# Two of three channel units displaced in SBUF from their plain rows, at a column read into a register, in place of a second fetch

## The chip, the cores and the metric

The kernel runs on 1 core of one Trainium2 chip. The metric is the device time in microseconds (us) of that core; lower is better. A profiled execution is one run of its own; its span is the time from its first to its last instruction.

## The reference, cut to what matters

x is float32 [16, 384, 32, 32]; the offset input is [48, 2], one pair for each group of 8 channels. Both normalisations take the mean and variance over groups of 12 channels.

```python
def _displace(x, offset):                 # 48 offsets, 8 channels (bind) each
    off_px = offset * 64.0
    off_int = round(off_px)               # whole pixels
    sub = off_px - off_int                # rest: a 3x3 Gaussian's centre
    iy = arange(h)[None, :] - dy[:, None] # dy, dx: off_int per channel
    ix = arange(w)[None, :] - dx[:, None]
    shifted = x[:, ch, clip(iy), clip(ix)] * (iy, ix inside the picture)
    return depthwise_conv3x3(shifted, gaussian(sub))   # padding SAME
def _hadamard(x):                         # over channels: pad 384 to 512, H/sqrt(512), cut to 384
    ...
x = x + _displace(_gn(x), offset)
x = x + _hadamard(_gn(x))
```

## The kernel before, in words

The 16 pictures are four quarters of four; the padded input holds, for each quarter and channel, four pictures of 1024 pixels in a row (`x_pad`). A picture's 384 channels are three tiles of 128 partitions in `ring`, which has 10 places. The first quarter's statistics and displacement make the start-up; then four windows of four pictures follow, each with the Hadamard products of quarter w and, beside them, the displacement of quarter w + 1.

Only slots (groups of 8 channels) whose displaced picture can be seen are worked on. Nine are kept in a fixed path (`FAST`), as three units: units 0 and 1 have four slots each, 32 partitions a slot (8 channels by 4 pictures) and 1024 columns; unit 2 has one slot, laid out as four bands of 256 columns. A unit g = 3q + u goes this way: `fetch` brings its rows twice from `x_pad`, once from the slot's own place into `plain`, once from a displaced place (`at[k][1]`) into `shifted`; ScalarE's `centre` (L629 to L633) applies the normalisation in place over all 128 partitions; TensorE turns 128x128 blocks (`transposes`, L786; the matmuls are L784); VectorE's `mask` (L1201, the operation is L1192, for bands L1197) zeroes what lies outside the picture; TensorE convolves (L803, bands L812); VectorE's `add` (L1215 to L1227) adds the result to `plain` and takes its statistics; GpSimd writes the new rows to DRAM (`leave`, L508 and L511), and when all three units are out, six indirect DMAs gather them into `ring` (L518). Slots beyond nine take a loop that does not run for this input.

The order of the work is written out by hand for every engine. SP issues in this order: three small inputs, loads 0 to 5 of `ring` (L415), then 18 reads of a register (L470, L471), `fetch(0, 1)` (shifted) and `fetch(0, 0)` (plain) (L432), loads 6 to 9, the shifted rows of units 0 and 1 of quarter 1; after the first gathers the shifted bands and the plain rows of quarter 1. In window w, picture j = 2: stores, the wait for the gathers of quarter w + 1 (`rows_back`, L438), a load, the shifted fetch of quarter w + 2; picture 3: a load, stores (L445), the plain fetch. A load waits for the stores of the picture that had its place. ScalarE's order in the start-up is the statistics (L617, L620) of pictures 0 to 3, the units' square root (L626), `centre` of three units, statistics of 4 to 7, the second square root, weights, `high` (L681). In a window it is `high`, `result_c` (L668), the square root, `centre` of three units, statistics and `high`, `result_c`. VectorE's start-up is the selection of slots, `slot_parameters` (L1023 to L1052), statistics (L1130), `means`, `spread_means`, `unit_moments`, `unit_scales` (L1185, L1186), `group_columns`, `index_rows`, `mask(0)`, `keep_moments`, `mask(1)`, statistics of picture 4, `add(0)`, `mask(2)`, `add(1)`, `add(2)`, the moments, the second scale (L1336), statistics of 5 to 7, `means(1)`. TensorE's is the sums (L764), transposes 0 and 1, convolution 0, transposes 2, convolutions 1 and 2, sums, then the products (L882 tile a, L889 tile b, L902 tile c).

A picture's product in a window waits for its gather and, over ScalarE's `high` and VectorE's `low` (L1358), for its parts; `result` (L1366) adds to `ring`.

## Time and profile before

| | us |
|---|---|
| median of 3 runs | 261.33 |
| lowest, highest | 260.29, 266.34 |
| profiled execution, own time | 262.19 |
| its span | 260.4 |
| TensorE busy (matmul) | 174.4 (67%) |
| VectorE busy | 176.3 (68%) |
| ScalarE busy | 120.2 (46%) |
| GpSimd busy | 75.1 (29%) |

In the rows, PE is TensorE's matmul, PEld its weight load, DVE VectorE, ACT ScalarE, POOL GpSimd, SP SyncE, which issues most DMAs; SPq and PEq are their instruction queues. Times are us from the span's start unless marked ns. Busy shares are averages over stages with different limits: which wait ends last is read stage by stage. 70.72 MB are moved by DMA.

### The profile page before, as it was taken

What the parts mean: (1) busy time and instruction counts of PE and PEld (TensorE: products, weight loads), DVE (VectorE), ACT (ScalarE), POOL (GpSimd) and SP (SyncE); (2) the same over time, 40 slices, a digit from 0 to 9 for tenths busy, and PEclk for the clock granted to TensorE, in tenths of its full rate; (3) what the DMA queues carried; (4) which work ended last, traced back from release to release, by engine and by line L of the source; (5) the groups of instructions that cost most, each with busy time, mean ns of one, the idle gap of its engine ahead of it and who ended that gap; (6) DMA issues with size and microseconds to landing.
All of it is one profiled execution on the core that took longest, in us unless ns stands there. A gap on an engine that the chain in (4) does not pass through costs nothing.

```text
span 260.4 us, 3923 instructions
## 1 busy us (share of the span) xinstructions
PE 174.4 (67%) x1228; PEld 91.1 (35%) x1228; DVE 176.3 (68%) x420; ACT 120.2 (46%) x172; POOL 75.1 (29%) x102
## 2 busy tenths in 40 slices
PE   1300169200699999667599996495399997899842
PEld 1300047100253755323247553132146554333310
DVE  2867659858656688834967887543867887286962
ACT  2577167860306972864339738731352111623200
POOL 0596071307600003483000021691000035940000
PEclk9999999955599999987979999859679998699995
DMA  6999999999466795269999799479994546826553
GB/s 202 384 416 410 332 245 379 412 391 210 132 182 249 223 381 215 100 209 329 347 333 358 277 342 418 138 240 273 358 317 159 227 192 204 302 86 246 242 242 161
DMA packets 23626, 70.72 MB, mean 272 GB/s; under 512 B 5952, under 2 KB 6976, under 8 KB 23024
## 3 DMA queue, kind: packets, MB, share of 16 engines
q1 hardware_dynamic: 18480, 60.96, 66.5%
q0 software_dynamic: 5120, 9.45, 11.3%
q8 instruction: 11, 0.18, 0.3%
q14 instruction: 15, 0.12, 0.1%
HBM read 60.95 MB, written 29.88 MB: 349 GB/s over the span
## 4 chain that ended last, share of the span: by engine, by line
PE 44%; DMA 21%; DVE 16%; issue 8%; SPq 4%; ACT 3%; POOL 2%; POOLq 0%; ACTq 0%; DVEq 0%
PE ps L902 16%; PE ps L882 8%; PE ps L889 8%; DMA ring<-x_rows,index 7%; DVE ring L1366 6%; PE ps L803 6%; DMA x_rows<-plain 5%; DMA shifted<-x_pad 4%; DMA ring<-x_pad 4%; PE ps L784 3%; DVE halves L1130 2%; POOL x_rows L511 2%; SPq L470 2%; SPq L471 1%; DVE plain L1222 1%
## 5 line engine op out<-in xcount | busy, mean ns | idle before, releaser
L1366 DVE SCALAR_TENSOR_TENSOR ring<-ps,out_bias,ring 128x1024 f32<-128x1024 f32 x35 | 44.6, 1280 | 19.2 <-PE ps L889 9.8
L617 ACT ACTIVATE junk<-ring 128x1024 f32<-128x1024 f32 x27 | 30.8, 1142 | 25.0 <-DMA ring<-x_pad 23.8
L882 PE MATMUL ps<-ring,w_a 128*128 128x512 f32 x64 | 35.5, 683 | 7.9 <-issue 3.8
L889 PE MATMUL ps<-parts,had_sb 128*128 128x512 f16 x128 | 32.4, 387 | 9.1 <-DVE ring L1366 4.4
L668 ACT ACTIVATE ring<-ps,out_bias 128x1024 f32<-128x1024 f32 x13 | 14.5, 1114 | 50.4 <-PE ps L902 50.4
L902 PE MATMUL ps<-ring,w_fold 128*128 128x512 f32 x52 | 32.7, 761 | 3.3 <-DVE ring L1366 3.3
L508 POOL DMA_DIRECT2D x_rows<-plain x8 | 5.0, 619 | 100.1 <-DVE plain L1222 100.1
L1358 DVE SCALAR_TENSOR_TENSOR parts<-ring,scale,parts 128x1024 f16<-128x1024 f32 x16 | 21.1, 1332 | 16.8 <-ACT parts L681 16.8
L518 POOL DMA_INDIRECT ring<-x_rows,index x24 | 24.6, 1026 | 25.3 <-issue 25.0
L681 ACT ACTIVATE parts<-ring,scale 128x1024 f16<-128x1024 f32 x16 | 17.9, 1140 | 29.7 <-PE ps L889 15.2
L620 ACT ACTIVATE junk<-ring 128x1024 f32<-128x1024 f32 x27 | 31.0, 1149 | 0.9
L1130 DVE BATCH_NORM_STATS2 halves<-ring 128x6 f32<-128x512 f32 x42 | 25.8, 678 | 5.5 <-DMA ring<-x_pad 5.4
L902 PE MATMUL ps<-ring,w_c 128*128 128x512 f32 x52 | 26.7, 639 | 0.0
L764 PE MATMUL ps<-means,sum_w 128*128 128x12 bf16 x28 | 1.3, 171 | 37.8 <-DVE means L1123 26.3
L803 PE MATMUL ps<-conv_w,flip 128*32 128x192 f32 (+2 forms) x640 | 22.9, 300 | 0.0
L882 PEld LDWEIGHTS ps<-ring,w_a 128*128 128x128 f32 x64 | 13.6, 222 | 25.6 <-issue 25.5
L889 PEld LDWEIGHTS ps<-parts,had_sb 128*128 128x128 f16 x128 | 11.9, 99 | 29.4 <-DVE ring L1366 7.1
L803 PEld LDWEIGHTS ps<-conv_w,flip 128*32 128x32 f32 x640 | 17.3, 114 | 4.5 <-issue 1.5
L1222 DVE TENSOR_TENSOR plain<-ps,plain 128x1024 f32<-128x1024 f32 (+1 forms) x12 | 11.4, 954 | 8.9 <-PE ps L803 7.5
L902 PEld LDWEIGHTS ps<-ring,w_fold 128*128 128x128 f32 x52 | 10.8, 230 | 13.8 <-issue 9.2
L784 PE MATMUL ps<-geo_sb,shifted 128*128 128x128 f32 x72 | 11.7, 308 | 4.4 <-ACT shifted L632 4.4
L764 PEld LDWEIGHTS ps<-means,sum_w 128*128 128x128 bf16 x28 | 1.1, 102 | 38.9 <-issue 38.9
(159 smaller groups left out, 220.8 us busy)
## 6 DMA issues: line engine op xcount, KB each, us to landing
ring<-x_pad SPq DMA_DIRECT2D x16, 1536.0 KB, 11.2
out<-ring SPq DMA_DIRECT2D x48, 512.0 KB, 4.7
shifted<-x_pad SPq DMA_DIRECT2D x32, 128.0 KB
plain<-x_pad SPq DMA_DIRECT2D x32, 128.0 KB, 9.2
x_rows<-plain POOLq DMA_DIRECT2D x8, 512.0 KB, 3.8
shifted<-x_pad SPq DMA_DIRECT2D x16, 32.0 KB, 7.0
plain<-x_pad SPq DMA_DIRECT2D x16, 32.0 KB, 7.9
x_rows<-plain POOLq DMA_DIRECT2D x16, 32.0 KB, 4.0
```

The costliest lines, as they stand in the source:

```text
L518: pool.indirect_dma_start(ring[:, t, first_place:first_place + 2, :].rearrange("p b n -> p (b n)"), None, x1_rows[q][0:BIND * slots, :].re ...
L617: act.activation(junk[:, :], image, ACT.Identity, bias=image[:, 0:1], scale=-1.0, accum_out=accum[:, q % 2, 0, t, b:b + 1]).then_inc(act_s ...
L620: act.activation(junk[:, :], image, ACT.Square, bias=image[:, 0:1], scale=-1.0, accum_out=accum[:, q % 2, 1, t, b:b + 1]).then_inc(act_sta ...
L681: act.activation(parts_of(n, 0, s), ring[:, 1 + s, place_of(n), :], ACT.Copy, scale=scale[:, q % 2, 1 + s, b:b + 1]).then_inc(high_done[s], 1)
L784: last = pe.transpose(home[:, j // 4, 128 * (j % 4):128 * (j % 4) + rows], shifted[0:rows, u, 128 * j:128 * (j + 1)], eye[0:rows, 0:rows])
L803: last = pe.matmul(home[32 * s:32 * s + 32, bank, 32 * (lo - 16 * bank):32 * (hi - 16 * bank)], pixels[:, j, 32 * s:32 * s + 32], conv_w[: ...
L882: pe.matmul(ps[n % 2][:, h, :], w_a[:, n % 4, :], ring[:, 0, place_of(n), 512 * h:512 * (h + 1)], start=True, stop=False, skip_group_check ...
L889: last = pe.matmul(ps[n % 2][:, h, :], had_sb[:, 128 * sign:128 * (sign + 1)], parts_of(n, part, s)[:, 512 * h:512 * (h + 1)], start=False ...
L902: last = pe.matmul(ps[n % 2][:, h, :], weight, ring[:, 2, place_of(n), 512 * h:512 * (h + 1)], start=False, stop=True, skip_group_check=True)
L1130: last = dve.bn_stats(halves[:, q % 2, t, b, h, :], ring[:, t, place_of(i), 512 * h:512 * (h + 1)])
L1358: dve.scalar_tensor_tensor(parts_of(n, 1, s), ring[:, 1 + s, place_of(n), :], scale[:, q % 2, 1 + s, b:b + 1], parts_of(n, 0, s), ALU.mult ...
L1366: dve.scalar_tensor_tensor(ring[:, t, place_of(n), :], pixels_of(ps[n % 2]), out_bias[:, q % 2, t, b:b + 1], ring[:, t, place_of(n), :], A ...
```

## The change

Units 0 and 1 are no longer fetched a second time. `plain` becomes the last three of four unit rows of a tile `with_margin`, whose first row GpSimd zeroes (and unit 2's row too, before the first fetch). `centre` reads each slot (32 partitions) from `with_margin` at a column that a register holds (`displaced`), and writes `shifted`; so a unit is four pieces. In the start-up both units are shared by ScalarE (slots 0 and 1) and VectorE (slots 2 and 3); in the windows unit 0 is shared so, and unit 1 is ScalarE's with all four. Unit 2's bands are fetched as before. `fetch(q)` is now one function: plain rows of all units, then the shifted bands. It stands where the shifted fetch of a window stood, and in the start-up behind the reads of the registers; the order of the loads is kept. `centre` waits for the plain rows of all units; `transposes` also for VectorE's pieces; `add` also for ScalarE's centring of unit 1. A third column of `place` holds the register's value. SP reads 10 registers instead of 18, ScalarE 8 and VectorE 4 before their statistics of picture 1. On VectorE, `centre(0)` and `centre(1)` stand ahead of `group_columns`, and `mask(0)` ahead of `index_rows`.

```diff
@@ -46,12 +46,17 @@
 SLOT = BIND * ROW
 STRIDE_Q = CHANNELS * ROW + 2 * PIXELS
 ORDER = (1, 0, 2)
-MORE_LINKS = 34
+MORE_LINKS = 35
 
 
 LATE = BATCH - 3
 
 SUM_PAIRS = [(a, b) for a in range(CT) for b in range(CT) if abs(a - b) <= 1]
+
+
+def act_slots(g):
+    return (0, 1) if g % UNITS == 0 or g == 1 else (0, 1, 2, 3)
+
 
 
 def dve_tiles(i):
@@ -159,7 +164,10 @@
 
         ring = sb("ring", [128, CT, RING, PIXELS])
         shifted = sb("shifted", [128, UNITS, PIXELS])
-        plain = sb("plain", [128, UNITS, PIXELS])
+
+
+        with_margin = sb("with_margin", [128, UNITS + 1, PIXELS])
+        plain = with_margin[:, 1:, :]
         flip = sb("flip", [128, 2, CHUNKS, 128])
         band_flip = sb("band_flip", [128, 2, (BANDS + 2) * 32])
         parts = sb("parts", [128, 2, 2, 1, PIXELS], FP16)
@@ -182,8 +190,8 @@
         norm = sb("norm", [128, FAST + 1, 2])
         view = sb("view", [128, FAST + 1, CHUNKS + 1])
         conv_w = sb("conv_w", [128, FAST + 1, TAPS_Y, TAPS_X])
-        place_f = sb("place_f", [128, FAST + 1, 2])
-        place = sb("place", [128, FAST + 1, 2], INT32)
+        place_f = sb("place_f", [128, FAST + 1, 3])
+        place = sb("place", [128, FAST + 1, 3], INT32)
         count_f = sb("count_f", [128, 2])
         count_i = sb("count_i", [128, 1], INT32)
         rank_f = sb("rank_f", [128, CT])
@@ -285,7 +293,7 @@
 
         off_in, per_in, geo_in, sums_in_done, had_in = (sem(name) for name in ("off_in", "per_in", "geo_in", "sums_in", "had_in"))
         load_in = [sem(f"load_in{k}") for k in range(RING)]
-        shifted_in = [sem(f"shifted_in{u}") for u in range(UNITS)]
+        bands_in = sem("bands_in")
         plain_in = [sem(f"plain_in{u}") for u in range(UNITS)]
         x1_out = [sem(f"x1_out{u}") for u in range(UNITS)]
         gathered = [[sem(f"gathered{t}_{k}") for k in range(2)] for t in range(CT)]
@@ -295,6 +303,8 @@
         pool_link = sem("pool_link")
         sel_ready = sem("sel_ready")
         view_ready = sem("view_ready")
+        margin_clear = sem("margin_clear")
+        centred_dve = sem("centred_dve")
         cleared = sem("cleared")
         in_view_done = sem("in_view_done")
         counted = sem("counted")
@@ -364,6 +374,16 @@
         more_split = sem("more_split")
         block = ctx.enter_context(nc.Block())
 
+        def displaced(u, s, column):
+
+
+            span = with_margin[32 * s:32 * s + 32, u:u + 3, :].rearrange("p u n -> p (u n)")
+            return span[:, ds(column, PIXELS)]
+
+        def columns_of(engine, slots):
+            engine.wait_ge(place_done, 1)
+            return {k: engine.value_load(place[0:1, k, 2:3], min_val=1, max_val=2 * PIXELS - 1) for k in slots}
+
         def place_of(i):
             return i % RING
 
@@ -414,22 +434,24 @@
                     sp.wait_ge(store_out[place_of(i)], 16 * CT)
                 sp.dma_start(ring[:, :, place_of(i), :], x_batch(i)).then_inc(load_in[place_of(i)], 16)
 
-            def fetch(q, which, units=range(UNITS)):
-                def rows(tile, u, s, which):
-                    if SLOTS_OF[u] == 1:
-                        return tile[32 * s:32 * s + 32, u, 0:WIDTH_OF[u]], x_bands(q, at[PER_UNIT * u][which])[:, s, :]
-                    return tile[32 * s:32 * s + 32, u, :], x_slot(q, at[PER_UNIT * u + s][which])
-
-                for u in units:
-                    if which == 1:
-                        if q:
-                            sp.wait_ge(flipped, UNITS * (q - 1) + u + 1)
-                    elif q:
+            def fetch(q):
+                if not q:
+                    sp.wait_ge(margin_clear, 1)
+                for u in range(UNITS):
+                    if q:
                         sp.wait_ge(x1_out[u], left(u, q - 1))
                         sp.wait_ge(x1_stat, UNITS * (q - 1) + u + 1)
                     for s in range(PER_UNIT):
-                        home, source = rows((plain, shifted)[which], u, s, which)
-                        sp.dma_start(home, source).then_inc((plain_in, shifted_in)[which][u], 16)
+                        here = slice(32 * s, 32 * s + 32)
+                        if SLOTS_OF[u] == 1:
+                            sp.dma_start(plain[here, u, 0:WIDTH_OF[u]], x_bands(q, at[PER_UNIT * u])[:, s, :]).then_inc(plain_in[u], 16)
+                        else:
+                            sp.dma_start(plain[here, u, :], x_slot(q, at[PER_UNIT * u + s])).then_inc(plain_in[u], 16)
+                u = UNITS - 1
+                if q:
+                    sp.wait_ge(flipped, UNITS * (q - 1) + u + 1)
+                for s in range(BANDS):
+                    sp.dma_start(shifted[32 * s:32 * s + 32, u, 0:WIDTH_OF[u]], x_bands(q, bands_at)[:, s, :]).then_inc(bands_in, 16)
 
             def rows_back(q):
 
@@ -467,20 +489,16 @@
             for i in range(2, QUARTER + 2):
                 load(i)
             sp.wait_ge(place_done, 1)
-            at = [(sp.value_load(place[0:1, k, 0:1], min_val=PIXELS, max_val=PIXELS + SLOT * (OFFSETS - 1)),
-                   sp.value_load(place[0:1, k, 1:2], min_val=1, max_val=2 * PIXELS + SLOT * (OFFSETS - 1) - 1))
-                  for k in range(FAST)]
-            fetch(0, 1)
-            fetch(0, 0)
+            at = [sp.value_load(place[0:1, k, 0:1], min_val=PIXELS, max_val=PIXELS + SLOT * (OFFSETS - 1)) for k in range(FAST)]
+            bands_at = sp.value_load(place[0:1, FAST - 1, 1:2], min_val=1, max_val=2 * PIXELS + SLOT * (OFFSETS - 1) - 1)
+            fetch(0)
             for i in range(QUARTER + 2, RING):
                 sp.wait_ge(load_in[place_of(i - 4)], 16)
                 load(i)
             active = sp.value_load(count_i[0:1, 0:1], min_val=0, max_val=OFFSETS)
-            fetch(1, 1, (0, 1))
             more_blocks(0)
             rows_back(0)
-            fetch(1, 1, (2,))
-            fetch(1, 0)
+            fetch(1)
             for n in range(BATCH):
                 w, j = n // QUARTER, n % QUARTER
                 if n >= 1 and n - 1 + RING < BATCH and j != 2:
@@ -492,9 +510,7 @@
                 if j == 2 and w + 2 < QUARTERS:
                     rows_back(w + 1)
                     load(n - 1 + RING)
-                    fetch(w + 2, 1)
-                if j == 3 and w + 2 < QUARTERS:
-                    fetch(w + 2, 0)
+                    fetch(w + 2)
             for n in range(BATCH - RING, BATCH):
                 sp.wait_ge(store_out[place_of(n)], 16 * CT * (n // RING + 1))
 
@@ -537,6 +553,8 @@
                 pool.tensor_scalar(w_c[:, n % 4, :], geo_of("h"), scale[:, q % 2, 2, b:b + 1], None, ALU.mult)
                 pool.tensor_scalar(w_a[:, n % 4, :], geo_of("h"), scale[:, q % 2, 0, b:b + 1], None, ALU.mult).then_inc(weights_ready, 1)
 
+            pool.memset(with_margin[:, 0, :], 0.0)
+            pool.memset(plain[:, UNITS - 1, :], 0.0).then_inc(margin_clear, 1)
             pool.memset(band_flip[:, :, 0:32], 0.0)
             pool.memset(band_flip[:, :, 160:192], 0.0).then_inc(bands_clear, 1)
             links = [0]
@@ -628,9 +646,21 @@
             def centre(g):
                 q, u = unit_of(g)
                 act.wait_ge(unit_ready, q + 1)
-                act.wait_ge(shifted_in[u], 16 * PER_UNIT * (q + 1))
-                act.activation(shifted[:, u, 0:WIDTH_OF[u]], shifted[:, u, 0:WIDTH_OF[u]], ACT.Identity,
-                               bias=unit_norm[:, q % 2, u, 1:2], scale=unit_norm[:, q % 2, u, 0:1]).then_inc(centred, 1)
+                scale_bias = [unit_norm[:, q % 2, u, k:k + 1] for k in range(2)]
+                if SLOTS_OF[u] == 1:
+                    act.wait_ge(bands_in, 16 * BANDS * (q + 1))
+                    act.activation(shifted[:, u, 0:WIDTH_OF[u]], shifted[:, u, 0:WIDTH_OF[u]], ACT.Identity,
+                                   bias=scale_bias[1], scale=scale_bias[0]).then_inc(centred, 1)
+                    return
+                for beside in range(UNITS):
+                    act.wait_ge(plain_in[beside], 16 * PER_UNIT * (q + 1))
+                if g >= UNITS:
+                    act.wait_ge(flipped, g - UNITS + 1)
+                for s in act_slots(g):
+                    here = slice(32 * s, 32 * s + 32)
+                    last = act.activation(shifted[here, u, :], displaced(u, s, shift_at[PER_UNIT * u + s]), ACT.Identity,
+                                          bias=scale_bias[1][here, :], scale=scale_bias[0][here, :])
+                last.then_inc(centred, 1)
 
             def more_blocks(q):
                 with act.If(active > FAST):
@@ -687,6 +717,7 @@
                 take_stats(0, t)
             act.wait_ge(exp_in, 1)
             act.activation(taps[:, 0:FAST, :], taps[:, 0:FAST, :], ACT.Exp, scale=-2.0).then_inc(exp_done, 1)
+            shift_at = columns_of(act, range(FAST - 1))
             for i in range(1, QUARTER):
                 for t in act_tiles(i):
                     take_stats(i, t)
@@ -788,6 +819,8 @@
             def transposes(g):
                 q, u = unit_of(g)
                 pe.wait_ge(centred, g + 1)
+                if len(act_slots(g)) < PER_UNIT and g % UNITS < 2:
+                    pe.wait_ge(centred_dve, g + 1 if g < 2 else g // UNITS + 2)
                 if g > 1:
                     pe.wait_ge(masked, 1 if g == 2 else g)
                 if g >= UNITS and u == 0:
@@ -1023,6 +1056,7 @@
                 link(dve.tensor_scalar(place_f[:, keep, 0:1], f, float(SLOT), float(PIXELS), ALU.mult, ALU.add))
                 link(dve.scalar_tensor_tensor(place_f[:, keep, 1:2], dy, -float(WIDTH), dx, ALU.mult, ALU.subtract))
                 link(dve.tensor_scalar(place_f[:, keep, 1:2], place_f[:, keep, 1:2], 1.0 - PIXELS, PIXELS - 1.0, ALU.max, ALU.min))
+                link(dve.tensor_scalar(place_f[:, keep, 2:3], place_f[:, keep, 1:2], float(PIXELS), None, ALU.add))
                 link(dve.tensor_tensor(place_f[:, keep, 1:2], place_f[:, keep, 1:2], place_f[:, keep, 0:1], ALU.add))
                 signal_place(dve.tensor_copy(place[:, keep, :], place_f[:, keep, :]))
 
@@ -1198,6 +1232,20 @@
                                          turned[:, 0, 0:256].rearrange("p (i r c) -> p i r c", i=2, r=BANDS),
                                          bc(view[:, k, 0:CHUNKS].rearrange("p (r i o) -> p i r o", i=2, o=1), [128, 2, BANDS, 32]), ALU.mult)
 
+            def centre(g):
+                q, u = unit_of(g)
+                for beside in range(UNITS):
+                    dve.wait_ge(plain_in[beside], 16 * PER_UNIT * (q + 1))
+                if g >= UNITS:
+                    dve.wait_ge(flipped, g - UNITS + 1)
+                dve.wait_ge(unit_ready, q + 1)
+                for s in range(PER_UNIT):
+                    if s not in act_slots(g):
+                        here = slice(32 * s, 32 * s + 32)
+                        last = dve.tensor_scalar(shifted[here, u, :], displaced(u, s, shift_at[PER_UNIT * u + s]),
+                                                 unit_norm[here, q % 2, u, 0:1], unit_norm[here, q % 2, u, 1:2], ALU.mult, ALU.add)
+                last.then_inc(centred_dve, 1)
+
             def mask(g):
                 q, u = unit_of(g)
                 dve.wait_ge(flipped, g + 1)
@@ -1218,6 +1266,7 @@
                 half = min(512, width)
                 sums = pixels_of(summed_of(g)) if u < 2 else band_ps
                 dve.wait_ge(convolved, g + 1)
+                dve.wait_ge(centred, UNITS * q + 2)
                 dve.wait_ge(plain_in[u], 16 * PER_UNIT * (q + 1))
                 dve.tensor_tensor(plain[:, u, 0:width], sums, plain[:, u, 0:width], ALU.add).then_inc(x1_ready, 1)
                 dve.wait_ge(x1_ready, g + 1)
@@ -1372,15 +1421,18 @@
             dve.wait_ge(geo_in, 16)
             slot_parameters(slice(0, FAST), FAST, link, lambda ins: ins.then_inc(place_done, 1), lambda ins: ins.then_inc(exp_in, 1),
                             all_slots, lambda: dve.wait_ge(exp_done, 1), lambda ins: ins.then_inc(taps_ready, 1), False)
+            shift_at = columns_of(dve, (2, 3, 6, 7))
             for i in range(1, QUARTER):
                 stats_at[i] = take_stats(i)
             means(0)
             spread_means(0)
             unit_moments(0)
             unit_scales(0)
+            centre(0)
+            centre(1)
             group_columns()
+            mask(0)
             index_rows()
-            mask(0)
             keep_moments(0)
             mask(1)
             stats_at[4] = take_stats(4)
@@ -1418,6 +1470,8 @@
                 low(n + 2, 0)
                 if units and w:
                     unit_scales(q)
+                if units:
+                    centre(g)
                 result(n + 1, 1)
                 if units:
                     keep_moments(q)
```

## Rows read from the trace of the kernel before

**Rows 1.** The page, 40 slices of 6.5 us: granted clock and DMA share in tenths.
```profile
PEclk9999999955599999987979999859679998699995
DMA  6999999999466795269999799479994546826553
```
**Rows 2.** The chain that ended last, in order of time: start us, us, what.
```profile
50.79 6.24 DMA x_rows<-plain
...
58.25 9.22 DMA ring<-x_rows,index
...
156.89 6.15 DMA x_rows<-plain
...
170.73 10.24 DMA ring<-x_pad
...
214.20 1.72 DMA x_rows<-plain
```
**Rows 3.** The timeline of ScalarE: start us, us, engine, line, op, shapes, [idle before].
```profile
33.74 1.24 ACT L632 ACTIVATE shifted<-shifted,unit_norm 128x1024 f32<-128x1024 f32 x1 [2.15 <-DMA shifted<-x_pad]
35.75 1.76 ACT L632 ACTIVATE shifted<-shifted,unit_norm 128x1024 f32<-128x1024 f32 x2 [0.77 <-DMA shifted<-x_pad]
...
82.14 2.85 ACT L632 ACTIVATE shifted<-shifted,unit_norm 128x1024 f32<-128x1024 f32 x3
...
135.94 2.87 ACT L632 ACTIVATE shifted<-shifted,unit_norm 128x1024 f32<-128x1024 f32 x3 [0.93 <-DVE unit_norm L1186]
...
170.50 2.19 ACT L681 ACTIVATE parts<-ring,scale 128x1024 f16<-128x1024 f32 x2 [2.40 <-issue]
...
192.85 2.87 ACT L632 ACTIVATE shifted<-shifted,unit_norm 128x1024 f32<-128x1024 f32 x3 [0.94 <-DVE unit_norm L1186]
```
**Rows 4.** The timeline of VectorE, start-up.
```profile
37.10 1.23 DVE L1192 TENSOR_TENSOR flip<-ps,view 128x1024 f32<-128x1024 f32 x1 [2.72 <-PE ps L784]
...
42.90 1.22 DVE L1222 TENSOR_TENSOR plain<-ps,plain 128x1024 f32<-128x1024 f32 x1
...
55.65 0.23 DVE L1336 RECIPROCAL scale<-root 128x12 f32<-128x12 f32 x1 [1.87 <-ACT root L650]
```
**Rows 5.** The timeline of TensorE: product 0, the transposes of unit 1, product 8.
```profile
67.61 3.75 PE L882 MATMUL ps<-ring,w_a 128*128 128x512 f32 x4 [2.93 <-DMA ring<-x_rows,index]
...
86.96 1.04 PE L784 MATMUL ps<-geo_sb,shifted 128*128 128x128 f32 x8
...
139.90 1.04 PE L784 MATMUL ps<-geo_sb,shifted 128*128 128x128 f32 x8
...
168.40 3.75 PE L882 MATMUL ps<-ring,w_a 128*128 128x512 f32 x4 [3.85 <-issue]
...
197.20 1.04 PE L784 MATMUL ps<-geo_sb,shifted 128*128 128x128 f32 x8
```
**Rows 6.** Windows: length, busy us of each engine, PEclk, DMA share, GB/s.
```profile
20.00:25.00 5.00, 0.00 (x0) 0.00 (x0) 3.63 (x7) 3.61 (x7) 3.60 (x7) 1.00 1.03 412
31.00:34.00 3.00, 0.00 (x0) 0.00 (x0) 2.27 (x13) 0.55 (x2) 0.61 (x1) 1.00 1.03 240
...
156.00:163.00 7.00, 5.00 (x33) 2.43 (x32) 5.60 (x21) 5.83 (x11) 1.39 (x3) 1.00 1.03 417
```
**Rows 7.** Groups of VectorE by line and form: busy us, mean ns.
```profile
L1222 DVE TENSOR_TENSOR plain<-ps,plain 128x1024 f32<-128x1024 f32 x8 | 9.8, 1223 | 7.5 <-PE ps L803 7.5
...
L1082 DVE TENSOR_SCALAR parts<-parts,wk 48x48 f32<-48x48 f32 x1 | 0.2, 242 | 0.0
```
**Rows 8.** The timeline of SP's queue: start us, us, line, what.
```profile
114.69 5.90 SPq L432 DMA_DIRECT2D shifted<-x_pad  x12
...
134.62 0.41 SPq L415 DMA_DIRECT2D ring<-x_pad  x1
...
147.95 0.40 SPq L415 DMA_DIRECT2D ring<-x_pad  x1
```
**Rows 9.** SP's reads of registers, line L470: ns, first and last start; nine more are L471.
```profile
L470 SPq TENSOR_LOAD <-place x9: 261/269/464, 10.4 to 19.4; - x9
```

## The prediction, made before the changed kernel was timed

> **What bounds the kernel now.** I read the page's 40 slices first. The reader is to see that the DMA digits stay at 9 for the first 65 us and again from about 116 to 163 us, while TensorE's clock dips only where TensorE idles [rows 1]. So two stages lean on the DMA and the rest does not. The chain in order of time says where those waits end the work: in the start-up the write of the new rows needs 6.24 us and the first gather 9.22 us, in the middle the write needs 6.15 us and the last load 10.24 us, while the same write at 214 us needs 1.72 us [rows 2]. Between these the chain is TensorE nearly without a gap (75 to 105, 133 to 158, 188 to 215 us), so there a delay of TensorE is a delay of the end. Then the rows by engine: ScalarE centres three units in 2.85 us [rows 3], VectorE has the start-up's long chain of small steps [rows 4], TensorE takes its transposes [rows 5].
>
> **What the windows of DMA add.** Transfers of 128 partitions move 412 GB/s, the fetches onto 32 partitions 240 GB/s at the same full share, so 1.18 MB of fetch is 4.8 us of DMA, against 3.9 us for a 1.57 MB load [rows 6].
>
> **Part 1, start-up.** SP saves 8 of its 18 reads of a register (0.55 us each [rows 9]), 4.4 us. This gives nothing: the queue is full of loads until about 29.5 us, and the fetches wait in it. ScalarE gets 8 such reads (4.4 us, estimated at SP's pace) ahead of its statistics of batch 1, VectorE 4 (2.2 us). Both have about 2 to 3 us of waits for loads there, so ScalarE's third batch of statistics ends at about 26.5 instead of 25.3 us and the unit scales come at about 33.2 instead of 32.0. GpSimd's two memsets lie in its idle first 9 us (it issues nothing before VectorE's selection), at a microsecond or two even if slow. The extra link of the slot parameters is 0.2 us before SP's reads, hidden as they are. All these are covered by the next wait; without that cover they would cost the 1.2 us.
>
> That wait: unit 0 was centred at 33.74 us, when its own shifted rows had landed, and unit 1 at 35.75, one unit (2.0 us of fetch) later [rows 3]. Now unit 0 waits for the plain rows of all three units, in the same place of the queue: 35.75 plus about 0.5 us for the bands, 36.3 us. Behind it wait, on ScalarE, the statistics of batches 4 to 7, on VectorE everything, on TensorE the transposes. Then 2 pieces on ScalarE. A piece has 32 partitions and all 1024 columns. No row shows a piece; the bounds are the full tile's 1.24 us (1.14 us pitch [rows 3]) and a quarter of it, 0.31. I take the full price, since instructions of 48 partitions are no cheaper here than their columns (48x48 in 0.24 us [rows 7]). So ScalarE is done at 38.7, the transposes (1.96 us at the slow start) at 40.7.
>
> VectorE has 4 pieces before anything else. For a tensor_scalar of 1024 columns the rows give 0.24 us (48 columns) and 1.22 us (a tensor_tensor of 1024 [rows 7]); I take 1.15 us of pitch, by the columns. It ends at 40.9; `group_columns` (1.25 us, formerly in the wait before 33.2) ends at 42.2; the mask of unit 0 starts at 42.2 instead of 37.10 [rows 4], 5.1 us late. `index_rows`, 1.3 us, formerly in the same wait, now stands between the masks: 6.4. From there on VectorE was dense, so the sum at 53.7 us is 6.5 us late. One wait goes: VectorE stood 1.87 us for the square root, behind ScalarE's statistics [rows 4]; ScalarE now ends its six tiles of 2.55 us at about 57.2 (from 41.9, behind the pieces), before it is asked at 60.2, and the wait is 0.36: 5.0 us late. The other cover is on TensorE: product 0 waited 2.93 us for the gather [rows 5]. With 1.05 MB of shifted rows of quarter 0 and 1.05 MB of quarter 1 gone, the loads are through at about 53 us, the rows' write needs nearer 2 us than 6.24, and the gather nearer 4 than 9.22 (first gather at 164.16 to the product at 168.40 [rows 5]), so it no longer ends last. **Start-up: 5.0 - 2.9 = +2.1 us.**
>
> The Trainium skill, "VectorE: DVE Perf Modes", section on the perf-mode tier table, says that a float32 tensor_scalar from SBUF to SBUF runs at two elements a cycle, a tensor_tensor at one. No row before shows a long one. By it a piece would be about 0.65 us, an estimate from that page; the mechanism is a rival below.
>
> **Part 2, the three later windows.** SP's 8 slot fetches and 4 band fetches become plain rows and bands in one go. The plain rows stand where the shifted stood; they are issued from 114.7 [rows 8], or behind the gathers in the first window, and are needed 20 us later, or 5 us later (82 against 77): no wait. The new wait for `flipped` and the one of `add` for `centred` are met by TensorE's own order. VectorE's two pieces (2.3 us) lie in its wait of 2.53 us ahead of 82.84 in the first window, and in the others behind a later stall; nothing.
> ScalarE is another matter. Unit 0 now is two pieces, unit 1 is four, all on ScalarE: 6 x 1.14 + 0.6 instead of 2.85 us. Window 1: start 82.14 [rows 3], unit 0 done at 84.5, in time for the transposes; unit 1 at 84.4 + 4.66 = 89.0 against 86.96 [rows 5]: **+2.0**. Window 2: start 135.94, unit 1 done at 142.9 against 140.06 (139.90 in [rows 5], with its overlap): **+2.85**. Window 3: 192.85, done at 199.85 against 197.36: **+2.5**. Behind it on ScalarE wait statistics and `result_c`, 4.6 us late; ScalarE's waits of 4 to 5 us on TensorE ahead of the next `result_c` take that back.
>
> **Part 3, the middle stage of DMA.** Load 13 waited for batch 3's stores, in front of which there was one fetch; that stays. The second fetch (4.8 us of DMA) stood between them and the stores of batch 4, which held load 14 until 147.95 [rows 8]. Without it load 14 starts 2.7 us earlier (not 4.8: batch 4's own results then bound it), and the queue is nearly empty when the rows of quarter 2 are written, 2.85 us later than now. The write then costs 2.0 instead of 6.15 us [rows 2]: **-4.15 us** at the gather and at load 15 behind it. Bounds: 0 (the queue, at 417 GB/s until 163 us [rows 6], is still full) and -4.4 (all of 6.15 less 1.72). ScalarE's 2.40 us and TensorE's 3.85 us of wait [rows 3, 5] can give it way, and load 15's landing at 180.99 comes as much earlier.
>
> **Sum:** 2.1 + 2.0 + 2.85 - 4.15 + 2.5 = +5.3 us on the profiled execution's 262.19 (span 260.4), 267.5; the median shown, 261.33, lies 0.9 lower, so 266.6 as a median.
>
> **Rivals.**
> (a) *Pieces are cheap on VectorE alone.* Two elements a cycle: four pieces take 2.4 us and end before TensorE's transposes do; the mask of unit 0 starts at 40.7, 3.6 late, and with `index_rows` and the square root 3.5 late; start-up +0.7 in place of +2.1. Median 265.2. The page named in part 1 would have it so. For it in the rows: nothing, there being no long tensor_scalar; against it: the long VectorE rows take 1.2 us for 1024 columns, though they have two sources [rows 7].
> (b) *Not slower: a piece costs by its partitions.* If a quarter of the partitions took a quarter to a half of the time (up to 0.6 us) on both engines, the four pieces of unit 1 would be over before 86.96, 140.06 and 197.36, the three stalls would be nothing, the start-up about 0, and the middle stage's -4.15 would stand alone: 257.2. It decides from 0.6 us a piece. Against it: the 48-partition row.
> (c) *The relief does not come.* Loads and stores move with the results, so the queue could be as full at the later write: 266.6 + 4.15 = 270.8. For it: the share is 1.03 up to 163 us.
> (d) *The clock.* After TensorE idles of 2 to 3 us its granted clock fell to half for about 3.5 us (the digits 5 in [rows 1]; product 8, four matmuls, 3.75 us after an idle of 3.85 [rows 5]). Three new stalls of 2 us, 1.8 us each if it falls: 272.0. Against it: idles under 1 us change nothing.
>
> **How the numbers follow.** The forecast has 0.37, (a) 0.25, (b) 0.06, (c) 0.2, (d) 0.12. The range goes from below (a) to (d), 262.5 to 272; (b) is left out. A measurement of this kernel can tell about 2%, that is 256.1 to 266.6. Faster 0.04 (the far end of b); slower: half of the forecast, a fifth of (a), all of (c) and (d), 0.55; the rest, 0.41, within 2%.
>
> **What would show it.** ScalarE's first centring at about 36.3 us, waiting for plain rows; two pieces of about 1.2 us; VectorE's pieces at 1.2 (or 0.65); a TensorE idle of about 2 us before the transposes of unit 1 in each later window, released by ScalarE; no wait for the gather before product 0; the write of quarter 2's rows landing in about 2 us. I am wrong if ScalarE's pieces are short, if the units' transposes do not wait, or if that write still takes 6 us.

## The result, and the profile after

The changed kernel takes 274.36 us (median of 10 runs, 271.49 to 278.50) against 263.74 us (259.05 to 266.41, 10 runs) for the kernel before in the same comparison: a ratio of 1.047 [1.039, 1.054]. It is slower, and by twice what was predicted (10.6 us between the medians, where 5.3 was forecast). Its profiled execution took 272.15 us (span 270.3). Some executions of every kernel run a per cent or two slower as a whole; ratios, here and below, leave them out and medians do not, so that a ratio is not the quotient of two medians, and the profiled executions of experiments 4, 6, 7 and 8 are such slower ones.

The page after: busy time of the engines, then clock and DMA digits over 40 slices of 6.8 us.
```profile
PE 174.1 (64%) x1228; PEld 89.8 (33%) x1228; DVE 183.8 (68%) x431; ACT 137.8 (51%) x186; POOL 77.0 (29%) x104
PEclk9999999955599999979869999788688899799999
DMA  6999999733924765459979799279923165745555
```
The eighth to tenth DMA digits (48 to 68 us) are 7, 3, 3 where [rows 1] has nines: the fetches of shifted rows are gone, as intended. The DMA moved 66.5 MB instead of 70.7. ScalarE, though, is busy 137.8 us instead of 120.2 and VectorE 183.8 instead of 176.3.

The groups of the new work (busy us, mean ns | idle before): ScalarE's pieces as the page has them, then VectorE's by line and form.
```profile
L661 ACT ACTIVATE shifted<-with_margin,unit_norm 32x1024 f32 x22 | 27.2, 1238 | 8.1 <-DMA with_margin<-x_pad 5.9
```
```profile
L1245 DVE TENSOR_SCALAR shifted<-with_margin,unit_norm 32x1024 f32 x10 | 8.1, 809 | 6.0 <-DMA with_margin<-x_pad 5.6
```
A ScalarE piece of 32 partitions takes 1238 ns, what a whole tile of 128 took in [rows 3] (1.24 us). A VectorE piece takes 809 ns.

ScalarE's timeline after, at the start and in the three windows:
```profile
37.57 5.01 ACT L661 ACTIVATE shifted<-with_margin,unit_norm 32x1024 f32 x4 [5.90 <-DMA with_margin<-x_pad]
...
85.12 7.49 ACT L661 ACTIVATE shifted<-with_margin,unit_norm 32x1024 f32 x6
...
140.17 7.51 ACT L661 ACTIVATE shifted<-with_margin,unit_norm 32x1024 f32 x6 [0.94 <-DVE unit_norm L1220]
...
199.34 7.51 ACT L661 ACTIVATE shifted<-with_margin,unit_norm 32x1024 f32 x6 [0.94 <-DVE unit_norm L1220]
```
TensorE's timeline after, to be laid beside [rows 5]:
```profile
70.70 3.75 PE L915 MATMUL ps<-ring,w_a 128*128 128x512 f32 x4
...
92.66 1.09 PE L815 MATMUL ps<-geo_sb,shifted 128*128 128x128 f32 x8 [2.19 <-ACT shifted L661]
93.68 2.72 PE L836 MATMUL ps<-conv_w,flip 128*32 128x160 f32 x80
...
147.74 1.09 PE L815 MATMUL ps<-geo_sb,shifted 128*128 128x128 f32 x8 [2.20 <-ACT shifted L661]
...
206.91 1.09 PE L815 MATMUL ps<-geo_sb,shifted 128*128 128x128 f32 x8 [2.20 <-ACT shifted L661]
207.93 4.38 PE L836 MATMUL ps<-conv_w,flip 128*32 128x160 f32 x80
```
In each window TensorE stands 2.2 us before the transposes of unit 1, and ScalarE's pieces release it. In the third window the 80 matmuls behind the stall take 4.38 us in place of 2.72.

**Where the 9.9 us of span came from.** The same instruction is looked up in both traces, and its start before is taken from its start after. Product 0 comes +3.1 late (70.70 against 67.61); unit 1's transposes in window 1 +5.7 (92.66, 86.96), so the window +2.6; in window 2 +7.8 (147.74, 139.90); load 15 lands +6.5 (187.49, 180.99); unit 1's transposes in window 3 +9.7 (206.91, 197.20), so +3.2 since the load; then +1.7 of slow matmuls behind them; and 1.5 are given back at the end. Between windows 1 and 2, 1.6 of before's time at half clock didn't recur, so window 2 itself cost about 3.7; between window 2 and load 15, 1.3 came back where 4.15 was forecast.

### The profile page after: what moved, and what is told of

Same layout as the page of the kernel before. It is cut to its first block, busy times and chain, and to the rows that moved or that the text cites. A ratio compares the mean times of both kernels' runs of the same rounds, so it can differ in the third digit from the quotient of the medians.

```text
span 270.3 us, 3897 instructions
## 1 busy us (share of the span) xinstructions
PE 174.1 (64%) x1228; PEld 89.8 (33%) x1228; DVE 183.8 (68%) x431; ACT 137.8 (51%) x186; POOL 77.0 (29%) x104
## 4 chain that ended last, share of the span: by engine, by line
PE 35%; DVE 24%; issue 13%; DMA 13%; ACT 7%; SPq 4%; POOL 1%; DVEq 0%; ACTq 0%; POOLq 0%
PE ps L935 13%; DVE ring L1415 7%; PE ps L836 6%; PE ps L915 6%; DMA with_margin<-x_pad 5%; PE ps L922 5%; ACT shifted L661 5%; DMA ring<-x_pad 4%; DVE halves L1164 4%; DVE parts L1407 2%; DMA x_rows<-with_margin 2%; SPq L492 2%; PE ps L815 1%; DMA ring<-x_rows,index 1%; SPq L449 1%
## 5 line engine op out<-in xcount | busy, mean ns | idle before, releaser
L698 ACT ACTIVATE ring<-ps,out_bias 128x1024 f32<-128x1024 f32 x13 | 14.5, 1112 | 47.8 <-PE ps L935 47.8
L922 PE MATMUL ps<-parts,had_sb 128*128 128x512 f16 x128 | 31.5, 380 | 11.0 <-ACT parts L711 4.5
L935 PE MATMUL ps<-ring,w_fold 128*128 128x512 f32 x52 | 33.6, 781 | 3.6 <-DVE ring L1415 3.6
L524 POOL DMA_DIRECT2D x_rows<-with_margin x8 | 5.0, 619 | 108.1 <-DVE with_margin L1271 108.1
L915 PE MATMUL ps<-ring,w_a 128*128 128x512 f32 x64 | 33.6, 650 | 1.9 <-issue 0.8
L661 ACT ACTIVATE shifted<-with_margin,unit_norm 32x1024 f32 x22 | 27.2, 1238 | 8.1 <-DMA with_margin<-x_pad 5.9
L1407 DVE SCALAR_TENSOR_TENSOR parts<-ring,scale,parts 128x1024 f16<-128x1024 f32 x16 | 20.8, 1316 | 13.7 <-ACT parts L711 9.3
L935 PE MATMUL ps<-ring,w_c 128*128 128x512 f32 x52 | 27.4, 651 | 0.0
L711 ACT ACTIVATE parts<-ring,scale 128x1024 f16<-128x1024 f32 x16 | 17.8, 1137 | 17.8 <-PE ps L922 12.8
L915 PEld LDWEIGHTS ps<-ring,w_a 128*128 128x128 f32 x64 | 13.0, 212 | 19.8 <-issue 19.0
L836 PEld LDWEIGHTS ps<-conv_w,flip 128*32 128x32 f32 x640 | 17.9, 116 | 4.9 <-issue 1.2
L1271 DVE TENSOR_TENSOR with_margin<-ps,with_margin 128x1024 f32<-128x1024 f32 (+1 forms) x12 | 11.5, 954 | 10.6 <-PE ps L836 9.1
L815 PEld LDWEIGHTS ps<-geo_sb,shifted 128*128 128x128 f32 x72 | 9.3, 159 | 23.8 <-ACT shifted L661 12.6
## 6 DMA issues: line engine op xcount, KB each, us to landing
ring<-x_pad SPq DMA_DIRECT2D x16, 1536.0 KB, 12.8
```

Source lines behind the costliest of these rows:

```text
L661: last = act.activation(shifted[here, u, :], displaced(u, s, shift_at[PER_UNIT * u + s]), ACT.Identity, bias=scale_bias[1][here, :], scale ...
L815: last = pe.transpose(home[:, j // 4, 128 * (j % 4):128 * (j % 4) + rows], shifted[0:rows, u, 128 * j:128 * (j + 1)], eye[0:rows, 0:rows])
L836: last = pe.matmul(home[32 * s:32 * s + 32, bank, 32 * (lo - 16 * bank):32 * (hi - 16 * bank)], pixels[:, j, 32 * s:32 * s + 32], conv_w[: ...
L915: pe.matmul(ps[n % 2][:, h, :], w_a[:, n % 4, :], ring[:, 0, place_of(n), 512 * h:512 * (h + 1)], start=True, stop=False, skip_group_check ...
L922: last = pe.matmul(ps[n % 2][:, h, :], had_sb[:, 128 * sign:128 * (sign + 1)], parts_of(n, part, s)[:, 512 * h:512 * (h + 1)], start=False ...
L935: last = pe.matmul(ps[n % 2][:, h, :], weight, ring[:, 2, place_of(n), 512 * h:512 * (h + 1)], start=False, stop=True, skip_group_check=True)
```

## The experiments

Each was timed against the kernel before; ratios are to it.

**1. VectorE takes half of unit 1 too.** In the windows ScalarE has four pieces and VectorE four; the wait of `transposes` for VectorE's pieces is adapted (not shown).
```diff
-    return (0, 1) if g % UNITS == 0 or g == 1 else (0, 1, 2, 3)
+    return (0, 1)
...
                 result(n + 1, 1)
                 if units:
+                    centre(g + 1)
                     keep_moments(q)
                     mask(g)
```


> Edit to the changed kernel: in the windows too VectorE takes slots 2 and 3 of unit 1, right behind result(n + 1, 1); ScalarE has four pieces instead of six. Theory 1 (ScalarE's six pieces hold up TensorE's transposes of unit 1 in each of three windows): TensorE's idle time of 2.2 us before these transposes goes, at most 1 us of it comes back where VectorE is late with its mask, and the kernel is 4 to 7 us faster than the changed one, a ratio to before of 1.015 to 1.03. Theory 2 (the loss is the start-up and TensorE's clock, and the stalls are only where other waits moved to): less than 2 us, a ratio of 1.04 or more.

Measured: 271.74 us, 1.033 [1.023, 1.044]. TensorE's timeline:
```profile
93.92 1.06 PE L815 MATMUL ps<-geo_sb,shifted 128*128 128x128 f32 x8 [0.86 <-DVE flip L1226]
...
150.83 1.06 PE L815 MATMUL ps<-geo_sb,shifted 128*128 128x128 f32 x8 [1.91 <-DVE flip L1226]
```
ScalarE no longer ends the wait before unit 1's transposes, but VectorE does: its masks (`flip`) stand behind the two new pieces, 1.6 us of them. The stall was mostly handed on; the ratio lies between what the two theories expected, and the drop against the changed kernel is within the intervals.

**2. The small steps go into the start-up's wait.** VectorE and the pieces change places.
```diff
-            centre(0)
-            centre(1)
             group_columns()
-            mask(0)
             index_rows()
             keep_moments(0)
+            centre(0)
+            centre(1)
+            mask(0)
```


> Edit to the changed kernel: group_columns, index_rows and keep_moments stand ahead of VectorE's first two centrings again, in the wait for the plain rows. Theory 1 (the start-up is a chain of VectorE, which is late by the pieces and by what was moved behind them): mask 1 starts at about 44.5 instead of 46.7 us, product 0 at 68.5 instead of 70.7, the kernel is 2 us faster, ratio to before 1.035 to 1.042. Theory 2 (the start-up is set by the landing of the plain rows and by ScalarE's pieces): no change of more than 0.5 us, ratio 1.045.

Measured: 273.60 us, 1.045 [1.033, 1.057]. Product 0 came at 68.73 us instead of 70.70, as hoped, and the gain of 1.9 was still there at 125 us (125.15 against 127.09). Then load 11 of `ring` took most of it. SP issued it 1.8 us earlier than in the changed kernel (118.23 against 120.04), but it landed only 0.3 us earlier, and ScalarE's next statistics wait for it. ScalarE in experiment 2, then in the changed kernel:
```profile
127.98 1.15 ACT L635 ACTIVATE junk<-ring 128x1024 f32<-128x1024 f32 x1 [5.58 <-DMA ring<-x_pad]
```
```profile
128.24 1.15 ACT L635 ACTIVATE junk<-ring 128x1024 f32<-128x1024 f32 x1 [3.89 <-DMA ring<-x_pad]
```
Window 2's stall ends at 147.39 us, 0.35 earlier than there. TensorE behind it, and that stretch in the view by windows (behind the busy times of the five engines: granted clock, DMA share, GB/s):
```profile
148.60 4.13 PE L836 MATMUL ps<-conv_w,flip 128*32 128x160 f32 x80
```
```profile
149.00:152.00 3.00, 3.00 (x68) 2.13 (x64) 0.93 (x1) 2.97 (x6) 0.00 (x0) 0.57 0.39 153
```
The convolutions behind the stalls of windows 2 and 3 both ran for the most part at half clock (0.57 is 1.2 GHz for most of the stretch, not 2.4). Window 2's, with the transposes ahead of it, took 1.6 us more than in the changed kernel. That came back by load 15, since the write of the new rows took less:
```profile
166.03 2.74 DMA x_rows<-with_margin
```
In the changed kernel it takes 4.79 us, and load 15 landed here at 187.03 against 187.49 us. The 0.7 us of lead that were left went in the last matmuls (1.79 us in place of 1.04), and the span was again 270.3. The gain at product 0 itself stands in one trace: the same start-up gave 70.27, 70.50 and 69.53 us in experiments 5, 7 and 8, whose first convolution took 4.53 to 4.78 us where this one took 3.23.

**3. Whole tiles on ScalarE.** Same transfers, waits and register reads, but one ScalarE instruction of 128 partitions a unit and none on VectorE. The displacement is left out: the pixels stay in place. TensorE's wait for VectorE's pieces is gone with the pieces.
```diff
-                for s in act_slots(g):
-                    here = slice(32 * s, 32 * s + 32)
-                    last = act.activation(shifted[here, u, :], displaced(u, s, ...
-                last.then_inc(centred, 1)
+                act.activation(shifted[:, u, :], plain[:, u, :], ACT.Identity, ...).then_inc(centred, 1)
```


> Edit to the changed kernel: a unit of slots is centred by one ScalarE instruction of 128 partitions out of its plain rows, VectorE's pieces are gone; the displacement is left out (the pixels stay where they are), fetches, waits and reads of registers are the changed kernel's. Theory 1 (the pieces are the loss, the fetches saved are a small gain): no idle time before the transposes in the windows, 0.5 to 4 us faster than the kernel before, ratio 0.985 to 1.0. Theory 2 (the merged fetch of 16 DMAs, the wait for all plain rows or the reads of registers carry the loss): ratio 1.02 or more.

Measured: 263.49 us, 1.003 [0.997, 1.009]. As far as the interval can tell, all of the loss is gone with the pieces. (In its trace product 0 is still 1.0 us late, at 68.62 us, behind the wait for the plain rows of all units.) But so is the forecast's gain: this kernel moves 4.2 MB less than the kernel before and isn't faster. Its chain, its SP queue and its DMA windows (share and GB/s are the last two columns):
```profile
157.94 6.09 DMA x_rows<-with_margin
```
```profile
136.21 0.40 SPq L435 DMA_DIRECT2D ring<-x_pad  x1
...
148.79 0.39 SPq L435 DMA_DIRECT2D ring<-x_pad  x1
```
```profile
134.00:136.00 2.00, 2.00 (x14) 0.95 (x13) 0.97 (x3) 1.22 (x2) 0.00 (x0) 0.91 0.59 242
136.00:138.00 2.00, 2.00 (x6) 0.76 (x4) 1.97 (x4) 1.08 (x2) 0.00 (x0) 1.00 0.34 66
```
The write takes 6.09 us, as in [rows 2]. Load 14 still follows load 13 after 12.6 us (13.3 in [rows 8]). The DMA share is 0.34 to 0.59 at 134 to 138 us, where the kernel before has 1.04 to 1.05: the freed time lies where SP waits for the results that free places in the ring, ahead of the burst in which the write is caught.

**4. Six pieces on the kernel before.** In the windows its unit 0 is centred in two pieces, unit 1 in four, in place, at fixed addresses; everything else stays.
```diff
+                pieces = 1 if not q else (2, 4, 1)[u]
+                for k in range(pieces):
+                    here = slice(128 // pieces * k, 128 // pieces * (k + 1))
```


> Edit to the kernel before: in the windows ScalarE centres unit 0 in two pieces of 64 partitions and unit 1 in four of 32, in place, at fixed addresses; the second fetch stays. Theory 1: the pieces alone cost what the change cost in the windows: TensorE idles 2 to 2.8 us before the transposes of unit 1, the kernel is 7 to 10 us slower than before, ratio 1.027 to 1.038; if the pitch is 1.25 us here too, it comes from starting at another partition than the instruction before, if it is 1.14, from the register in the address. Theory 2 (the loss is in the fetches and waits): ratio below 1.01.

Measured: 271.39 us, 1.032 [1.021, 1.043]. Its ScalarE and TensorE timelines in window 1, and the group of the 32-partition pieces:
```profile
85.40 8.12 ACT L635 ACTIVATE shifted<-shifted,unit_norm 64x1024 f32<-64x1024 f32 x7
...
92.95 1.09 PE L788 MATMUL ps<-geo_sb,shifted 128*128 128x128 f32 x8 [2.20 <-ACT shifted L635]
```
```profile
L635 ACT ACTIVATE shifted<-shifted,unit_norm 32x1024 f32<-32x1024 f32 x12 | 14.8, 1237 | 0.2
```
The pieces alone cost the kernel before 3.2% and make the same stall of 2.20 us. They cost 1237 ns without any register in the address, so neither the displacement nor the register is to blame but the number of instructions. Taking the pieces out removes the loss (experiment 3) and putting them into the kernel before makes one (experiment 4): together they settle the main cause.

**5. Does the clock matter?** Experiment 2 with six useless matmuls (128x512, result thrown away) in the stall.
```diff
                 if units:
+                    for _ in range(6):
+                        pe.matmul(summed[:, 0, :], had_sb[:, 0:128], had_sb[:, 0:512], start=True, stop=True)
                     transposes(g + 1)
```


> Edit to e2 (the changed kernel with the small steps first): TensorE does six matmuls of 128x512 whose result is thrown away (about 1.3 us at full clock) ahead of unit 1's transposes in each window, where it idled 2.2 us. Theory clock (an idle time of 2 us there lowers the granted clock for the convolution behind it, as it did in windows 2 and 3 of e2): no half clock in the convolution of unit 0, 2 to 3 us faster than e2, ratio to before 1.033 to 1.037. Rival (the clock falls whatever TensorE does there, or rarely): same as e2, ratio 1.042 to 1.048.

Measured: 270.60 us, 1.036 [1.025, 1.047]. In window 2:
```profile
149.02 1.09 PE L815 MATMUL ps<-geo_sb,shifted 128*128 128x128 f32 x8 [0.91 <-ACT shifted L661]
```
The idle is 0.91 us, and in none of the three windows is the convolution behind it at half clock (2.72 us each). The median is below experiment 2's with more work on the bounding engine, but the intervals overlap, so it isn't shown that the total gained. One trace with three full-clock convolutions would not show either that the slow ones belong to the stall. All kept traces together speak for it: of nine convolutions of unit 0 behind a stall of 2.2 us (the changed kernel, experiments 2 and 4) five took 3.45 to 4.38 us, and of ten behind an idle of 0.66 to 1.91 us (experiments 1, 5, 7 and 11) none took more than 2.72.

**6. Whole tiles, and the fetch behind the last load.** Experiment 3 (displacement left out) with the plain fetch issued one result later, behind the load and the stores.
```diff
                     load(n - 1 + RING)
-                    fetch(w + 2)
...
+                if j == 3 and w + 2 < QUARTERS:
+                    fetch(w + 2)
```


> Edit to e3 (whole tile, displacement left out): in the windows the fetch is issued one picture later, behind a load and three stores, where the plain fetch was in the kernel before. Theory queue (the gain of the saved DMA is lost because the fetch stands as one block of 5.3 us in front of load 12 and the stores that load 13 waits for): load 14 is issued 2 to 5 us earlier against product 4, the write of quarter 2's bands lands in 2 to 3 us instead of about 5, product 8 starts 2 us or more earlier, ratio to before 0.985 to 0.995. Rival (the middle stage is full of stores and loads alone, so that the place of the fetch is worth nothing): ratio 1.0 to 1.005.

Measured: 262.27 us, 0.995 [0.988, 1.001]. Load 14 is issued at 145.93 instead of 148.79 us, and the chain's write is shorter:
```profile
159.58 4.18 DMA x_rows<-with_margin
```
So the remaining fetch had held the ring's loads back: in experiment 3 its 16 DMAs keep SP's queue busy from 115.93 to 123.92 us, ahead of load 12. The write is 1.9 us shorter (6.09 to 4.18, where 2 to 3 us in all were expected), but in this trace it also began 1.6 us later, behind slow matmuls at 73 to 78 us, so that it ended only 0.3 us earlier (163.76 against 164.03). The 0.8% between the ratios lies inside the intervals.

**7. Both repairs, moments last.** Experiments 1 and 2 together, with `keep_moments` behind the mask.
```diff
                     centre(g + 1)
-                    keep_moments(q)
                     mask(g)
+                    keep_moments(q)
```


> Edit to e2: in the windows VectorE takes slots 2 and 3 of unit 1 as in e1, and keep_moments stands behind the mask of unit 0. Theory 1 (in e1 ScalarE's stall was traded for a wait of 0.9 to 1.9 us for VectorE's mask): this wait falls by 1.1 us to under 1 us in each window; 6 to 8 us faster than the changed kernel, ratio 1.015 to 1.02. Rival: VectorE is now the bound in the windows and its 1.6 us more a window comes through whole, ratio 1.03 or more.

Measured: 267.31 us, 1.019 [1.008, 1.031]. TensorE in window 2:
```profile
145.63 1.06 PE L815 MATMUL ps<-geo_sb,shifted 128*128 128x128 f32 x8 [0.76 <-DVE flip L1226]
```
Before unit 1's transposes a stall of 0.76 us remains in windows 2 and 3, and none in window 1. By the ratios (1.047 to 1.019) more than half of the loss is recovered with the same number of pieces, only shared and ordered otherwise; by the upper end of the interval, 1.031, it would be a third.

**8. TensorE does its products first.** Experiment 2, with `add_c` and `product_c` ahead of unit 1's transposes.
```diff
-                if units:
-                    transposes(g + 1)
-                    convolve(g)
                 add_c(n + 1)
                 product_c(n + 2)
+                if units:
+                    transposes(g + 1)
+                    convolve(g)
```


> Edit to e2: TensorE does add_c(n + 1) and product_c(n + 2) (3.6 us) ahead of the transposes of unit 1 and the convolution of unit 0 in place of behind them; ScalarE keeps its six pieces. Theory 1 (the loss in the windows is TensorE standing still for ScalarE's pieces, with other work ready): the idle time of 2.2 us before unit 1's transposes goes, about 1 us before those of unit 0 in windows 2 and 3 stays; 6 to 9 us faster than e2, ratio 1.01 to 1.02. Rival (VectorE's additions and the gather, which come 3.6 us later for unit 0, are what the end waits for): ratio 1.035 or more.

Measured: 275.37 us, 1.051 [1.040, 1.062], where 1.01 to 1.02 was expected. The 2.2 us are gone, but VectorE has its own written order and now waits for the transposes:
```profile
97.29 1.23 DVE L1226 TENSOR_TENSOR flip<-ps,view 128x1024 f32<-128x1024 f32 x1 [4.67 <-PE ps L815]
```
TensorE then waits for VectorE up to 1.2 us at several places of each window. Reordering one engine was not enough here.

**9. The kernel before, without its early fetch.** Shifted rows of quarter 1 are fetched behind the write of the new rows, not ahead of the gathers.
```diff
-            fetch(1, 1, (0, 1))
             more_blocks(0)
             rows_back(0)
-            fetch(1, 1, (2,))
+            fetch(1, 1)
```


> Edit to the kernel before: the shifted rows of units 0 and 1 of quarter 1 (1.05 MB) are fetched behind the first gathers in place of ahead of them, nothing else. Theory queue: what made the write of the rows 6.24 us and the first gather 9.22 us long in the start-up was the transfers that stood in the DMA engines with them, and this can be had without displacing in SBUF: product 0 starts 1 to 2.9 us earlier, ratio to before 0.989 to 0.996. Rival (VectorE's means of quarter 1 are as late as the gather, or the later fetch comes too late for the centring at 82 us): ratio 0.998 or more.

Measured: 258.79 us against 261.43, 0.997 [0.989, 1.005]. One window and TensorE's product 0:
```profile
58.00:61.00 3.00, 0.00 (x0) 0.00 (x0) 3.00 (x6) 0.00 (x0) 2.39 (x3) 0.50 0.14 45
```
```profile
65.18 3.76 PE L881 MATMUL ps<-ring,w_a 128*128 128x512 f32 x4
```
The DMA share is 0.14 where [rows 1] has a full slice, and product 0 comes 2.4 us earlier than in [rows 5]. That is what moving the fetches is worth at product 0 in this trace, and it needs no displacement.

**10. That, with the windows' fetch later too.**
```diff
                     load(n - 1 + RING)
-                    fetch(w + 2, 1)
                 if j == 3 and w + 2 < QUARTERS:
+                    fetch(w + 2, 1)
                     fetch(w + 2, 0)
```


> Edit to e9: in the windows the shifted fetch stands one picture later, behind load 12 and the stores of picture 3, directly ahead of the plain fetch. Theory queue: load 13 is issued earlier, and the middle write of the rows is shorter, as in e6 against e3: 1 to 2 us faster than e9, ratio 0.982 to 0.992. Rival: the two fetches (9.6 us of DMA) now stand together ahead of load 13 and the stores of picture 4, so that load 14 and the middle write stay where they are: within 0.5 us of e9.

Measured: 259.28 us, 0.996 [0.986, 1.005]. The profiled execution had the shortest span of all (254.5 us), with the middle write at 5.64 and the last load at 8.01 us (6.15 and 10.24 in [rows 2]):
```profile
153.66 5.64 DMA x_rows<-plain
...
166.82 8.01 DMA ring<-x_pad
```
Against experiment 9 nothing was gained (259.28 to 258.79 us), as the rival had it. Neither 9 nor 10 can be told from the kernel before: both ratios lie just below 1, and both intervals reach past it.

**11. The best of the changed kernel.** Experiment 7 with experiment 6's late fetch.
```diff
                     load(n - 1 + RING)
-                    fetch(w + 2)
...
+                if j == 3 and w + 2 < QUARTERS:
+                    fetch(w + 2)
```


> Edit to e7 (small steps first, unit 1 shared in the windows, keep_moments behind the mask): the fetch of the windows stands one picture later as in e6. Theory 1 (what is left of the loss is the pieces, 0.6 us to 1.1 us of stall before each of the transposes, and the start-up): 1 to 2 us faster than e7, ratio 1.008 to 1.016. Rival: in the windows the plain rows are needed for the centring and come too late when fetched one picture later: slower than e7.

Measured: 262.32 us against 261.43, 1.010 [1.002, 1.017]. It computes all that the changed kernel does, at a cost of about 1% against the kernel before (experiment 7's interval overlaps its own). So the change can be brought back nearly to even, and no version of it that ran beats the kernel before.

## Why the prediction was right in kind and wrong in size

Slower was the likeliest case, and it came by the mechanism named: ScalarE's pieces hold TensorE. The size was wrong: +5.3 us of span were forecast and +9.9 came, and the median of 274.36 us lies above the range's 272. (The kernel before, too, was 2.4 us slower in this comparison than the 261.33 us that the forecast stood on.) The term that failed most is the relief of the middle stage. Step by step:

**A piece at the full price: right.** "I take the full price" held on ScalarE: 1238 ns. Rival (b), cheap by partitions, is refuted. What was mis-sized is the pitch. The 1.14 us was read from whole tiles that follow each other, of which experiment 3 has two in 2.37 us. Pieces that start at another partition each follow at 1.25 us: six in 7.49. Experiment 4 has the 1.25 at fixed addresses too, so it isn't the register. Six pieces make 0.65 us for each window, the windows' +2.0, +2.85 and +2.5 becoming +2.6, +3.7 and +3.2; in all 2.1 us of the error.

**VectorE's piece: between forecast and rival (a).** 0.81 us, where 1.15 was taken and the rival had 0.6. By the Trainium skill, "VectorE: DVE Perf Modes", section on the perf-mode tier table, I had estimated 0.65. The trace agrees with its direction, faster than a tensor_tensor of the same columns (0.81 against 1.22), and not quite with the size.

**Start-up +2.1: it was +3.1.** The piece began at 37.57, not 36.3, since the plain rows of three units landed later than the sum of the old waits let expect. The mask of unit 0 began here:
```profile
42.31 1.22 DVE L1226 TENSOR_TENSOR flip<-ps,view 128x1024 f32<-128x1024 f32 x1
```
That is 5.2 us late (5.1 predicted), which is luck: a later start and shorter pieces cancel. The failed step stands behind it. The small steps between the two masks took 3.2 us, where the forecast had 2.4 (`keep_moments` as before and 1.3 for `index_rows`), so that the mask of unit 1 began 7.3 us late (39.38 before) and not 6.4:
```profile
46.70 1.22 DVE L1226 TENSOR_TENSOR flip<-ps,view 128x1024 f32<-128x1024 f32 x1
```
VectorE's reciprocal came at 61.45, 5.8 late, not 5.0. The gather's wait did vanish, and what TensorE waits for instead is VectorE:
```profile
70.48 0.33 PE L795 MATMUL ps<-means,sum_w 128*128 128x12 bf16 x7 [10.36 <-DVE means L1157]
```
In experiment 2's trace 2.0 of these 3.1 us are gone once the small steps stand ahead of the pieces; the other 1.0 stands in experiment 3 too, which has no pieces.

**Middle relief -4.15: it was -1.3**, and this is the largest failed step. "The write then costs 2.0 instead of 6.15 us": it cost 4.79.
```profile
164.79 4.79 DMA x_rows<-with_margin
```
The forecast had load 14 issued 2.7 us earlier and the write begun 2.85 us later, which puts 14.5 us between the two in place of 8.9, and it took the queue to be nearly empty by then. Neither held. The distance grew to 12.8 us only, and the write was still caught. How long it took goes with this distance in all eleven traces in which it stands on the chain:

| traces | load 14's issue to the write's start, us | the write, us |
|---|---|---|
| before, experiments 9, 3 | 8.9, 8.9, 9.2 | 6.15, 6.14, 6.09 |
| experiments 10, 7 | 10.2, 10.4 | 5.64, 5.67 |
| after, experiments 1, 5, 8, 6 | 12.8, 12.8, 13.2, 13.6, 13.7 | 4.79, 4.84, 4.58, 4.61, 4.18 |
| experiment 2 | 15.1 | 2.74 |

By these rows 14.5 us would give about 3.3 us (an estimate, between the last two lines), not 2.0. Experiment 3 has every saved byte and no stalls, and the distance stays at 9.2: the saved time fell into idle DMA while SP waited for ring places, and the burst ahead of the write kept its bytes. So the 1.4 us by which the changed kernel's write is shorter go with its standing later behind the load, and what delays the write is in part paid back by it. The kernels of the table differ in other things as well; none moved the write alone. Rival (c) was nearest on this term, at a chance of 0.2: it let none of the relief come, and 1.3 of 4.15 came.

With the pitch and the relief as they were measured the sum would have been 5.3 + 2.1 + 2.9 = +10.3 us, against the 9.9 of the spans. That these are so near is luck in part: the start-up's 1.0 and the clock's 1.7 are missing in it, and so are the 1.6 and 1.5 that came back.

**The clock, rival (d): partly.** It was priced at three stalls of 1.8 us. One of the three convolutions behind a stall was slow (+1.7), two in experiment 2, none in experiment 5. Between windows the opposite occurred: four matmuls that took 3.46 us in the kernel before took 1.88 here, the 1.6 in the account above. Against (d) the prediction said that idles under 1 us change nothing. The trace of the kernel before speaks against that: TensorE's only idles since 105 us there are 0.99, 0.81 and 0.36 us, and the four matmuls behind them took 3.65 us, where four of the same took 1.98 at full clock.
```profile
109.63 3.65 PE L902 MATMUL ps<-ring,w_fold 128*128 128x512 f32 x4 [0.36 <-DVE ring L1366]
```
Which stall is followed by half clock stays open.

**Costs set at nothing: right.** The reads of registers, the memsets and the new waits for `centred` and `flipped` end no wait on TensorE in the trace after, and experiment 3, which keeps them but for the wait for VectorE's pieces, is even with the kernel before. The eight reads on ScalarE fitted into an idle of 2.9 us, where 4.4 had been estimated.

## What to carry to other kernels

On ScalarE an instruction over a quarter of the partitions took what a whole tile took (1.24 us), so a layout trick that turns one instruction into four is priced at four, against what the next engine waits for; share the pieces and move small steps out of their way before judging it. Bytes saved counted for nothing here, because the freed time did not lie in the burst that delays something on the path: look at which wait the queue's engine stands in just behind the transfer that goes. A microsecond won early is kept only up to the next transfer that everybody waits for, and one lost ahead of a crowded write comes back in part (experiment 2 has both). And an order written out by hand on several engines has to be changed as a whole: changed on one alone it moved the stall to the next (experiments 1 and 8).

## What the runs showed of the hardware that was not expected

ScalarE's instructions of 1024 columns followed each other every 1.14 us when they were whole tiles and every 1.25 us when each started at another group of 32 partitions. VectorE's float32 tensor_scalar of 32x1024 with scalars from SBUF took 0.81 us, against 1.22 for a tensor_tensor of 1024 columns (which reads PSUM too). And after idles of the same 2.2 us TensorE's granted clock was sometimes 1.00 and sometimes 0.57 to 0.59 over the 3 us behind; here window 3's in the changed kernel:
```profile
209.00:212.00 3.00, 3.00 (x65) 2.34 (x60) 0.26 (x1) 0.00 (x0) 0.00 (x0) 0.59 0.02 5
```
